# One-hot blocks with four rows side by side, ramps written whole, and one embedding unit split early

## What was changed

Each group still has 16 rows, but the rows lie in four sets of four: the innermost dimension of `lo_onehot`, `hi_word` and the two ramps is `SIDE = 4` in place of 16, and the two halves of the ids are interleaved in the sets (the host lays `ids` out so). TensorE's operands for one row now step by 8 bytes in place of 32; the matmuls, their number and their sizes are the same. VectorE's compares have the same number of elements, in runs of 4 rows. The ramps have a quarter of their old size; GpSimd writes them whole, the high one first, and ScalarE's two copies that doubled them are gone. `EARLY_SPLITS` is 1 in place of 2, and ScalarE does that split after the last group's high one-hots and the two tables behind them, ahead of the last two tables. `ids` and what is made of them have two dimensions in place of three; the mask is made in the old order.

```diff
-G = 16
-GROUPS = ROWS // G
+G, SIDE = 16, 4
+GROUPS, SETS = ROWS // G, G // SIDE
...
-EARLY_SPLITS = 2
+EARLY_SPLITS = 1
...
-            lo_onehot = sb("lo_onehot", [P, ONEHOTS, 2, P, G], BF16, early)
-            hi_word = sb("hi_word", [P, ONEHOTS, 2, HI_WORDS, G], U16, early)
-            lo_ramp = sb("lo_ramp", [P, P, G], U16, early)
-            hi_ramp = sb("hi_ramp", [P, HI_WORDS, G], U16, early)
+            lo_onehot = sb("lo_onehot", [P, ONEHOTS, 2 * SETS, P, SIDE], BF16, early)
+            hi_word = sb("hi_word", [P, ONEHOTS, 2 * SETS, HI_WORDS, SIDE], U16, early)
+            lo_ramp = sb("lo_ramp", [P, P, SIDE], U16, early)
+            hi_ramp = sb("hi_ramp", [P, HI_WORDS, SIDE], U16, early)
...
         def per_row(ids, g, values):
 
-            return ids[:, :, g * G:(g + 1) * G].unsqueeze(2).broadcast_to([P, 2, values, G])
+            sets = ids[:, 2 * g * G:2 * (g + 1) * G].rearrange("p (s r) -> p s r", r=SIDE)
+            return sets.unsqueeze(2).broadcast_to([P, 2 * SETS, values, SIDE])
 
         def per_value(ramp, values):
 
-            return ramp[:, :, :].unsqueeze(1).broadcast_to([P, 2, values, G])
+            return ramp[:, :, :].unsqueeze(1).broadcast_to([P, 2 * SETS, values, SIDE])
...
-            nc.gpsimd.iota(lo_ramp[:, :, 0:G // 2], pattern=[[1, P], [0, G // 2]], base=0,
+            nc.gpsimd.iota(hi_ramp[:, :, :], pattern=[[2 * P, HI_WORDS], [0, SIDE]], base=P,
                            channel_multiplier=0).then_inc(ramps_ready, 1)
-            nc.gpsimd.iota(hi_ramp[:, :, 0:G // 2], pattern=[[2 * P, HI_WORDS], [0, G // 2]], base=P,
+            nc.gpsimd.iota(lo_ramp[:, :, :], pattern=[[1, P], [0, SIDE]], base=0,
                            channel_multiplier=0).then_inc(ramps_ready, 1)
...
-            for i, ramp in enumerate((lo_ramp, hi_ramp)):
-                act.wait_ge(ramps_ready, 3 + i)
-                nc.scalar.activation(ramp[:, :, G // 2:], ramp[:, :, 0:G // 2], ACT.Copy).then_inc(ramps_doubled, 1)
-            for u in range(EARLY_SPLITS):
-                split_high(u)
             for g in range(GROUPS):
                 hi_onehots(g)
                 if g > 0:
                     for i in group_tables(g - 1):
                         take_table(i)
+            for u in range(EARLY_SPLITS):
+                split_high(u)
             for i in group_tables(GROUPS - 1):
                 take_table(i)
...
-                    dve.wait_ge(ramps_doubled, 2)
+                    dve.wait_ge(ramps_ready, 4)
...
-            split_low(0)
-            split_low(1)
+            for u in range(EARLY_SPLITS):
+                split_low(u)
 
             dve.wait_ge(table_taken, TABLES)
             for u in range(E_UNITS):
                 hist_weight(u)
-                if u > 1:
+                if u >= EARLY_SPLITS:
                     split_low(u)
...
-                            last = nc.tensor.matmul(table[:, i % TABLE_SLOTS, j, 0:HI], lo[0:TILE_IDS, t, :, b],
-                                                    hi[0:TILE_IDS, t, :, b, :], start=t == 0, stop=t == 1)
+                            half, r = 2 * (b // SIDE) + t, b % SIDE
+                            last = nc.tensor.matmul(table[:, i % TABLE_SLOTS, j, 0:HI], lo[0:TILE_IDS, half, :, r],
+                                                    hi[0:TILE_IDS, half, :, r, :], start=t == 0, stop=t == 1)
```

More of the change, by code:

```diff
@@ L84 @@
 assert 4 * EXTRA * 2 * HID <= 2 * G * ONEHOTS * 2 * (P + HI_WORDS)
-EARLY = 2 * G * (2 * ONEHOTS + 1) * (P + HI_WORDS) + (2 * 4 + 5 * 2) * 2 * ROWS + 2 * HI * ROWS
+EARLY = 2 * (2 * G * ONEHOTS + SIDE) * (P + HI_WORDS) + (2 * 4 + 5 * 2) * 2 * ROWS + 2 * HI * ROWS
 SPARE = EARLY - 4 * (EXTRA * 2 * HID + STAGE * 2 * NCOL + 2 * HID + 7 * KT * ROWS)
@@ L170, in build @@
         with ExitStack() as early:
-            lo_onehot = sb("lo_onehot", [P, ONEHOTS, 2, P, G], BF16, early)
-            hi_word = sb("hi_word", [P, ONEHOTS, 2, HI_WORDS, G], U16, early)
-            lo_ramp = sb("lo_ramp", [P, P, G], U16, early)
-            hi_ramp = sb("hi_ramp", [P, HI_WORDS, G], U16, early)
-            raw_ids = sb("raw_ids", [P, 2, ROWS], I32, early)
-            from_end = sb("from_end", [P, 2, ROWS], F32, early)
-            no_item = sb("no_item", [P, 2, ROWS], BF16, early)
+            lo_onehot = sb("lo_onehot", [P, ONEHOTS, 2 * SETS, P, SIDE], BF16, early)
+            hi_word = sb("hi_word", [P, ONEHOTS, 2 * SETS, HI_WORDS, SIDE], U16, early)
+            lo_ramp = sb("lo_ramp", [P, P, SIDE], U16, early)
+            hi_ramp = sb("hi_ramp", [P, HI_WORDS, SIDE], U16, early)
+            raw_ids = sb("raw_ids", [P, 2 * ROWS], I32, early)
+            from_end = sb("from_end", [P, 2 * ROWS], F32, early)
+            no_item = sb("no_item", [P, 2 * ROWS], BF16, early)
             mask = sb("mask", [P, 2, ROWS], BF16, early)
-            item = sb("item", [P, 2, ROWS], U16, early)
-            lo_id = sb("lo_id", [P, 2, ROWS], U16, early)
-            hi_id = sb("hi_id", [P, 2, ROWS], U16, early)
+            item = sb("item", [P, 2 * ROWS], U16, early)
+            lo_id = sb("lo_id", [P, 2 * ROWS], U16, early)
+            hi_id = sb("hi_id", [P, 2 * ROWS], U16, early)
             counts = sb("counts", [P, HI, ROWS], U16, early)
@@ L236, in build @@
         ramps_ready = sem("ramps_ready")
-        ramps_doubled = sem("ramps_doubled")
         dve_step = sem("dve_step")
@@ L281, in load_unit @@
                 sp.dma_start(raw_of(u)[:, 0:width(u)], src).then_inc(raw_loaded[raw_slot(u)], 16)
-            sp.dma_start(raw_ids[:, :, :], ids).then_inc(ids_loaded, 16)
+            sp.dma_start(raw_ids[:, :], ids).then_inc(ids_loaded, 16)
             for step in load_order():
@@ L453, in find_items @@
                 dve.wait_ge(ids_loaded, 16)
-                nc.vector.tensor_scalar(from_end[:, :, :], raw_ids[:, :, :], 0.0, wrap[:, :], ALU.is_lt, ALU.mult)\
+                nc.vector.tensor_scalar(from_end[:, :], raw_ids[:, :], 0.0, wrap[:, :], ALU.is_lt, ALU.mult)\
                     .then_inc(dve_step, 1)
-                nc.vector.tensor_scalar(no_item[:, :, :], raw_ids[:, :, :], 0.0, bad_hist[:, :], ALU.is_equal, ALU.mult)
+                nc.vector.tensor_scalar(no_item[:, :], raw_ids[:, :], 0.0, bad_hist[:, :], ALU.is_equal, ALU.mult)
                 steps[0] += 1
                 dve.wait_ge(dve_step, steps[0])
-                then(nc.vector.scalar_tensor_tensor(raw_ids[:, :, :], raw_ids[:, :, :], is_retr[:, :], from_end[:, :, :],
+                then(nc.vector.scalar_tensor_tensor(raw_ids[:, :], raw_ids[:, :], is_retr[:, :], from_end[:, :],
                                                     ALU.add, ALU.add))
-                then(nc.vector.scalar_tensor_tensor(item[:, :, :], raw_ids[:, :, :], float(ITEMS), no_item[:, :, :],
+                then(nc.vector.scalar_tensor_tensor(item[:, :], raw_ids[:, :], float(ITEMS), no_item[:, :],
                                                     ALU.min, ALU.max))
             def split_items():
-                nc.vector.tensor_scalar(hi_id[:, :, :], item[:, :, :], -P & 0x3FFF, None, ALU.bitwise_and)\
+                nc.vector.tensor_scalar(hi_id[:, :], item[:, :], -P & 0x3FFF, None, ALU.bitwise_and)\
                     .then_inc(dve_step, 1)
-                nc.vector.tensor_scalar(lo_id[:, :, :], item[:, :, :], P - 1, None, ALU.bitwise_and)\
+                nc.vector.tensor_scalar(lo_id[:, :], item[:, :], P - 1, None, ALU.bitwise_and)\
                     .then_inc(dve_step, 1)
@@ L472, in count_ids @@
             def count_ids():
-                nc.vector.tensor_scalar(mask[:, :, :], raw_ids[:, :, :], 0.0, None, ALU.not_equal)\
-                    .then_inc(mask_ready, 1)
+                nc.vector.tensor_scalar(mask[:, :, :].rearrange("p t (s r) -> p s t r", r=SIDE),
+                                        raw_ids[:, :].rearrange("p (s t r) -> p s t r", t=2, r=SIDE),
+                                        0.0, None, ALU.not_equal).then_inc(mask_ready, 1)
             def onehots(g):
@@ L587, in make_tables @@
                 lo = lo_onehot[:, slot]
-                hi = hi_word[:, slot].rearrange("p t j g -> p (t j g)").bitcast(FP8)\
-                    .rearrange("p (t j g c) -> p t j g c", t=2, g=G, c=2)
+                hi = hi_word[:, slot].rearrange("p s j r -> p (s j r)").bitcast(FP8)\
+                    .rearrange("p (s j r c) -> p s j r c", s=2 * SETS, r=SIDE, c=2)
                 for i in group_tables(g):
@@ L631, in _ @@
             for _ in range(KEEP_BUSY):
-                nc.tensor.matmul(hist_sum, lo_onehot[:, 0, 0, :, 0], lo_onehot[:, 0, 0, 0:512 // G, :],
+                nc.tensor.matmul(hist_sum, lo_onehot[:, 0, 0, :, 0], lo_onehot[:, 0, 0, :, :],
                                  start=True, stop=True)
@@ L723 @@
     ids[:, TILE_HIST:TILE_IDS] = retr.T.reshape(2, TILE_RETR, BATCH)
-    ids = ids.reshape(2, P, CORES, ROWS).transpose(2, 1, 0, 3)
```

(1 more changed line is left out.)

## The program it belongs to

```python
# sequence_ids [1024, 200], retrieved_indices [1024, 50], 12500 items, hidden 512
mask = (sequence_ids != 0)[..., None]
gathered = item_embeddings[jnp.clip(sequence_ids - 1, 0)]
seq_emb = jnp.where(mask, gathered, 0.0)
denom = jnp.maximum(mask.sum(axis=1), 1).astype(seq_emb.dtype)
pooled = seq_emb.sum(axis=1) / denom
user_rep = pooled @ W_rec.T + b_rec
retrieved = item_embeddings[retrieved_indices].mean(axis=1)
concat = jnp.concatenate([user_rep, retrieved], axis=1)
gate = jax.nn.sigmoid(concat @ gate_W.T + gate_b)
fused = gate * user_rep + (1.0 - gate) * retrieved
logits = fused @ proj_W.T + proj_b
```

## Where the time went without the edit

| | us |
|---|---|
| median of 3 runs | 217.67 |
| lowest and highest | 216.02, 218.02 |
| span of the profiled execution, slowest core | 214.5 |
| spans of the eight cores | 212.7 to 214.5 |
| PE, DVE, ACT busy | 199.4, 164.4, 161.8 |

### Its profile

The page is one execution under the profiler, slowest core; times in us unless marked ns, Lnnn a source line. Parts: engine busy times, 40 slices in busy tenths (PEclk is TensorE's granted clock), DMA queues, the critical chain, the costliest instruction groups (busy, mean ns, idle before and its releaser), DMA issues.

```text
span 214.5 us, 2948 instructions; the slowest of 8 cores (212.7 to 214.5 us)
## 1 busy us (share of the span) xinstructions
PE 199.4 (93%) x1097; PEld 167.8 (78%) x1097; DVE 164.4 (77%) x207; ACT 161.8 (75%) x214; POOL 2.6 (1%) x8
## 2 busy tenths in 40 slices
PE   0079999999999999999999999999999999999994
PEld 0079999778888888888888879977878787878784
DVE  5979991689779777777877751778878888788870
ACT  5489997977777777777777736358888888888862
POOL 4000000000000000000000000000000000000000
PEclk9999999999999999999999999999999999999999
DMA  5999999989999999999999999918989999995223
GB/s 105 310 309 326 359 337 306 302 274 309 329 307 352 330 294 281 290 338 317 323 314 336 332 329 322 352 53 184 364 298 318 330 289 345 302 330 207 97 99 143
DMA packets 17604, 61.38 MB, mean 286 GB/s; under 512 B 2666, under 2 KB 3125, under 8 KB 17333
## 3 DMA queue, kind: packets, MB, share of 16 engines
q1 hardware_dynamic: 15106, 54.63, 79.7%
q10 hardware_dynamic: 2483, 6.55, 7.6%
HBM read 54.70 MB, written 6.47 MB: 285 GB/s over the span
## 4 chain that ended last, share of the span: by engine, by line
PE 91%; DMA 4%; ACT 2%; issue 1%; DVE 0%; SPq 0%; ACTq 0%
PE psum L609 40%; PE psum L597 12%; PE psum L703 11%; PE psum L705 11%; PE psum L704 11%; DMA raw<-emb 4%; PE psum L684 2%; PE psum L678 2%; PE psum L667 2%; PE psum L624 1%; ACT high L333 1%; ACT hi_word L319 1%; ACT counts L310 0%; PE psum L659 0%; DVE pooled L558 0%
## 5 line engine op out<-in xcount | busy, mean ns | idle before, releaser
L333 ACT ACTIVATE high<-raw 128x1024 fp32r<-128x1024 f32 (+1 forms) x81 | 85.2, 1052 | 29.7 <-PE psum L609 19.4
L504 DVE TENSOR_TENSOR low<-raw,high 128x1024 fp32r<-128x1024 f32 (+1 forms) x81 | 98.1, 1212 | 7.1 <-ACT high L333 5.8
L609 PE MATMUL psum<-high,weight 128*128 128x512 f32 x196 | 76.5, 390 | 0.3 <-DVE weight L498 0.3
L609 PE MATMUL psum<-low,weight 128*128 128x512 f32 x196 | 76.3, 389 | 0.0
L609 PEld LDWEIGHTS psum<-high,weight 128*128 128x128 f32 x196 | 36.8, 188 | 8.2 <-ACT counts L310 0.7
L609 PEld LDWEIGHTS psum<-low,weight 128*128 128x128 f32 x196 | 36.8, 188 | 7.6
L703 PE MATMUL psum<-high,mix_high 128*128 128x500 f32 (+1 forms) x104 | 40.3, 387 | 0.0
L705 PE MATMUL psum<-high,mix_low 128*128 128x500 f32 (+1 forms) x104 | 39.6, 381 | 0.0
L704 PE MATMUL psum<-low,mix_high 128*128 128x500 f32 (+1 forms) x104 | 39.5, 379 | 0.0
L597 PE MATMUL psum<-hi_word,lo_onehot 125*128 125x98 fp8e5 x256 | 25.1, 279 | 12.0 <-ACT hi_word L319 12.0
L597 PEld LDWEIGHTS psum<-hi_word,lo_onehot 125*128 125x128 bf16 x256 | 24.9, 147 | 12.0 <-issue 12.0
(11 more groups left out here) (64 smaller groups left out, 61.6 us busy)
## 6 DMA issues: line engine op xcount, KB each, us to landing
raw<-emb SPq DMA_DIRECT2D x49, 512.0 KB, 12.4
raw<-w_proj SPq DMA_DIRECT2D x32, 500.0 KB, 14.7
raw_extra<-w_proj SPq DMA_DIRECT2D x18, 500.0 KB, 11.3
logits<-stage ACTq DMA_DIRECT2D x12, 500.0 KB, 8.0
wgate_sb<-w_gate SPq DMA_DIRECT2D x1, 2048.0 KB, 19.8
wrec_sb<-w_rec SPq DMA_DIRECT2D x1, 1024.0 KB, 20.4
logits<-stage ACTq DMA_DIRECT2D x2, 125.0 KB, 2.0
raw_ids<-ids SPq DMA_DIRECT2D x1, 128.0 KB, 2.2
```

What stands on the lines that cost most here:

```text
L333: nc.scalar.activation(high[:, u % PARTS, 0:width(u)], raw_of(u)[:, 0:width(u)], ACT.Copy).then_inc(high_ready, 1)
L504: nc.vector.tensor_tensor(low[:, u % PARTS, 0:width(u)], raw_of(u)[:, 0:width(u)], high[:, u % PARTS, 0:width(u)].bitcast(F32), ALU.subtract)\
L609: last = nc.tensor.matmul(to, weight[:, u % PARTS, t, which, :], part[:, u % PARTS, t * HID:(t + 1) * HID], start=tile == 0 and part is hi ...
```

## Measured

The kernel now needs 1.6% less time.

| | before | after |
|---|---|---|
| median us | 217.67 | 213.11 |
| lowest and highest | 216.02, 218.02 | 213.04, 213.84 |
| span of the profiled execution, slowest core | 214.5 | 212.0 |
| spans of the eight cores | 212.7 to 214.5 | 210.5 to 212.0 |

The ratio after to before is 0.9844, with a 95% interval of 0.981 to 0.9877: 1.2 to 1.9% faster, 2.7 to 4.1 us. Run again on another occasion beside the kernel before, the changed kernel took 212.98 us to 216.97, a ratio of 0.9827 (0.9776 to 0.9877). One of the seven runs of the kernel before in that series was a slow one of 229.19 us, which counts in its median of 216.97 (216.67 without it) and not in the ratio. Forecast were 214.0 us.

The account below looks back on a forecast made before the run. TensorE was taken to set the pace until the tables are taken, its start held up by ScalarE's unit splits. A gain of 4.5 us less a 0.8 us hole gave 217.67 - 3.7 = 214.0 us, 8 in 10 between 212.6 and 215.8.

Parts of the forecast that it names:

- The start: Table stage: ScalarE can begin the first high one-hots at 5.8 us, so TensorE starts at 8.0 us, 4.0 us earlier.
- The end of the tables: Table stage: ScalarE's work put end to end takes the last table at about 33.5 us, was 38.0; 4.5 us gained.
- The cheaper matmuls buy little: Table matmuls: smaller operand step buys little; VectorE needs 3.1 us a group, ScalarE about as much, the same as TensorE.
- The hole before unit 1: After the last table: unit 1's preparation takes about 3.0 us, TensorE has 1.8 us of matmuls; a 0.8 us hole opens.
- The rest shifts as it is: Behind the hole: TensorE has no idle time to absorb anything, so everything later moves by the same amount.
- The sum.: Whole kernel: 4.5 us gained less 0.8 us given back is 3.7 us, from 217.67 to 214.0 us.

## Looking back

### Why the prediction was right, and which of its terms were off

**The main cause.** The table stage, ahead of the sums, ended 4.1 us sooner on the slowest core, by two causes that overlap. The kernel before started its table matmuls at 12.03 us, since ScalarE's first high one-hots stood behind the splits of two units and the second unit lands late; and TensorE then needed 25.1 us for 256 matmuls, 98 ns each. With the split behind the last one-hots the first table matmul comes at 8.0 to 8.8 us, and with operands that step by 8 bytes a matmul costs 55 ns, so that VectorE's compares (3.09 us a group) set the pace. The last table was taken at 33.9 us on the slowest core, where it was 38.0. With the splits back in front and the cheap matmuls kept, the kernel took 214.21 us to 216.23 of the kernel before (ratio 0.9903, 0.9871 to 0.9935); with only the splits moved and the old step of 32 bytes, 214.16 us (ratio 0.99, 0.9875 to 0.9925); with both, 0.9844 (0.981 to 0.9877). Each alone gains about 1%, both 1.6%, not 2%: each takes away one limit, and the next one stands close behind. The intervals of the times are too wide to part 1.6 from 2%; the traces do it. The last table was taken, in the mean of the eight cores of one execution, at 37.1 us before, at 34.3 with either part alone, and at 33.4 with both: 2.8 us for each, and 3.7 for both.

How close the next limit stands is seen in the kernel before, in the busy time of its engines in one stretch of the tables (PE, PEld, DVE, ACT, POOL, then granted clock, DMA share, GB/s):

```profile
16.24:28.67 12.43, 12.43 (x131) 12.43 (x130) 12.43 (x9) 12.43 (x13) 0.00 (x0) 1.00 1.00 336
```

TensorE, VectorE and ScalarE are all busy for 12.43 of 12.43 us. Almost halving TensorE's work there takes the period of a group from 3.14 us (25.11 / 8) to 3.09, no more. What the cheaper matmuls give lies at the ends: the last group's own matmuls (1.75 in place of 3.1 us where the clock is full), and, where the splits stay in front, the groups that VectorE has made in advance and that TensorE can now catch up on (4.48 us for the first 64 matmuls).

**The start: forecast for 8.0 us, measured at 8.0 to 8.8.** VectorE's first compare waits for the ids, and the slowest core's ids were used at 3.63 us where they had been at 3.00. The step held. It also has an effect that was not forecast: the second unit's landing differs from core to core, so that the kernel before started its tables at 10.05 to 12.03 us, and the time is that of the slowest core. In the changed kernel the cores' spans lie 0.7 to 1.5 us apart in eight executions; with the splits back in front they lay 1.6 to 3.2 us apart in four, although the median core was hardly slower (210.8 to 211.1 us, to 210.6 to 210.9).

**The end of the tables: forecast for 33.5 us, measured at 32.9 to 33.9 over the eight cores.** The sum (two splits out of ScalarE's way, one back in, 3.1 us a group) held. But the forecast had put ScalarE's work end to end, and up to the last group VectorE set the pace: ScalarE waited 5.6 us in all for its compares, and VectorE has 13% of the chain of waits to ScalarE's 1%. The number still fitted since both need nearly the same for a group: 3.09 us VectorE, and 3.00 ScalarE where it set the pace, with the splits in front.

**"The cheaper matmuls buy little": too small.** With the old step, and the splits moved, the last table came at 34.1 to 34.6 us and the kernel at 214.16; with the 8-byte step it came about 1 us sooner and the kernel at 212.98 and 213.11. That is about 1.1 us, or a quarter to a third of the gain, and alone it would have been 1% of the time. The prediction reckoned with the earlier start already made, and so called the second of two overlapping gains small.

**The compares in runs of four: no loss.** VectorE set the pace of the groups, so a loss of rate would have cost time. It took 2287 ns for 4096 16-bit elements in runs of four; in runs of 16 before it was 2285, and 2291 in runs of eight.

**The hole before unit 1: forecast 0.8 us, measured 0.5 on seven cores, and on the slowest core none, with 1.1 lost to the clock.** Where it opened the mechanism was right: unit 1 waits for its low part. On a core whose clock was full the whole time (start us, us, engine):

```profile
31.59 1.24 PE L616 MATMUL psum<-lo_onehot 128*128 128x512 bf16 x5
31.73 1.53 ACT L295 ACTIVATE counts<-psum 128x784 uint16<-128x784 f32 x2
...
33.73 0.47 PE L593 MATMUL psum<-high,weight 128*128 128x512 f32 x1 [0.90 <-DVE weight L481]
...
34.90 1.22 DVE L487 TENSOR_TENSOR low<-raw,high 128x1024 fp32r<-128x1024 f32 x1
...
35.42 0.39 PE L593 MATMUL psum<-low,weight 128*128 128x512 f32 x1
...
36.17 0.50 PE L593 MATMUL psum<-high,weight 128*128 128x512 f32 x1 [0.36 <-DVE low L487]
```

Unit 0's last matmul starts at 35.42, and the next would follow 0.23 us later, at 35.65; it starts at 36.17. From the last table (33.26) to unit 1 are 2.9 us, where the kernel before had 40.40 - 37.99 = 2.4.

On the core that set the time of this execution it was not so. Its clock was at half from the last group until 36 us:

```profile
32.85 2.33 PE L616 MATMUL psum<-lo_onehot 128*128 128x512 bf16 x5
34.63 0.99 PE L593 MATMUL psum<-high,weight 128*128 128x512 f32 x1
35.41 0.63 PE L593 MATMUL psum<-low,weight 128*128 128x512 f32 x1
35.84 0.54 PE L593 MATMUL psum<-high,weight 128*128 128x512 f32 x1
```

The five wide matmuls that stand between the tables and the sums took 2.33 us in place of 1.24, and unit 0's first three were slow too. From the last table (33.91) to unit 1 (37.38) are 3.5 us, 1.1 more than before, and no hole opened: unit 1's first matmul started 0.23 us after the start of unit 0's last, as between any two. In a second profiled execution the one core with such a clock needed the same 3.5 us (33.31 to 36.82). So the slowest core gave back 1.1 us to the clock, which the forecast put at nothing, and none to the wait for the low part; that 1.1 is near the forecast 0.8 is luck.

**"The rest shifts as it is": held.** From the first transpose of the gate stage to the last matmul both kernels need 84.5 us (211.46 - 126.98, 208.44 - 123.98). TensorE was busy throughout, and matmuls that come 3 us sooner were not held up by the loads.

**The sum.** Forecast were 3.7 us. By the ratio the gain is 3.4 us (2.7 to 4.1); the medians, 217.67 and 213.11, differ by 4.6. The kernel before has executions from 216.0 to 218.2 us, the changed one from 212.9 to 213.8: part of the gain is this narrower spread. The loss that the forecast lacked, TensorE's clock at half in the newly idle stage, was small in the median: with 16 more matmuls in each idle time the clock stayed full and the kernel took 212.99 us, where the changed kernel took 213.11 and 212.98.

The ramps, the third part of the change, have no share: with them doubled by ScalarE again, whole at 2.7 us while the ids are split until 5.1, the kernel took 212.68 us, beside 212.98.

### What to carry to other kernels

Where several engines are all busy in a stage, work out for each part of a change what it gives alone and what it gives behind the others: overlapping gains don't add, and the order in which one counts them decides which looks worthless. Take work that waits for a late DMA out of the way of what releases the critical engine, even where the median core gains little, since the slowest core sets the time. For TensorE operands that pick one of several interleaved rows, look at the step in bytes: 8 bytes cost 55 ns a matmul here, 16 and 32 cost 97 and 98.

### What the runs showed of the hardware

- A 125x98 table matmul with its weight load takes 98 ns at a step of 32 bytes, 97 at a step of 16, and 55 at 8; the trace's weight load of one is 145 to 147 ns in the first two cases and 114 ns in the third.
- With TensorE idle for 1.34 us of every 3.09, the granted clock falls to half (0.50) on some cores at some times and on others not, at the same work: in one execution core 0 had it at 20 us, core 1 only from about 29, core 5 never. A group then takes 2.80 us in place of 1.75. It costs nothing while that is under VectorE's 3.09, and something only at the very end: of the two cores, in two profiled executions, whose clock was at half through the last group and all five of the wide matmuls behind it, one started unit 1 at 37.38 us, where the others did at 35.8 to 36.5, and one at 36.82, where the others did at 35.7 to 36.6. Core 0, then core 5 of the changed kernel (busy us and counts of PE, PEld, DVE, ACT and POOL, granted clock, DMA share, GB/s):

```profile
20.00:24.00 4.00, 3.02 (x35) 2.80 (x36) 4.00 (x4) 4.00 (x6) 0.00 (x0) 0.50 1.00 343
```

```profile
20.00:24.00 4.00, 1.93 (x36) 1.80 (x37) 4.00 (x4) 4.00 (x6) 0.00 (x0) 1.00 0.94 351
```

- The first group after 8 us without any matmul takes 2.77 to 2.78 us on all eight cores, the duration of a half clock, while the record says 1.00 for that stretch:

```profile
8.00:11.50 3.50, 2.78 (x32) 2.59 (x32) 3.50 (x3) 2.10 (x3) 0.00 (x0) 1.00 1.12 298
```

The record seems to hold full clock until its first change; that is inferred from the durations. The kernel with only the splits moved, at a step of 32 bytes, ran its first 35 matmuls in 3.55 us, about 101 ns each, hardly slower than its later ones (98 ns): at that step something other than the clock seems to set the rate. No run here has the 32-byte step at a clock recorded as half, so that stays an inference.
